# Scores kept in PSUM and masked in place, one PSUM bank for the products with x

**Trace summary.** How to read it: one execution, slowest core, us unless ns; L and a number is a source line. 1 busy time by engine, 2 the same in 40 slices (tenths; PEclk the granted TensorE clock), 3 DMA queues, 4 the chain that set the end, 5 groups by cost and what they waited for, 6 DMA issues and landing times.

```text
span 687.7 us, 10818 instructions
## 1 busy us (share of the span) xinstructions
PE 616.4 (90%) x3504; PEld 433.9 (63%) x3504; DVE 471.9 (69%) x760; ACT 399.4 (58%) x535; POOL 417.0 (61%) x278
## 2 busy tenths in 40 slices
PE   5777989998998989999998989999999899898966
PEld 2555547865676557865686557855687567765735
DVE  8893997179842996279734996289726985288535
ACT  5856764775475754776375745676477555634312
POOL 7846886639781786649671896558763986113401
PEclk9979999999999999999999999999999999999969
DMA  6202200003000300003000300002001004700001
GB/s 237 76 1 61 81 35 2 1 4 110 3 2 4 112 3 3 0 4 110 2 2 4 112 3 3 1 19 95 3 0 34 3 3 90 157 5 0 1 0 62
DMA packets 11984, 24.98 MB, mean 36 GB/s; under 512 B 5912, under 2 KB 9368, under 8 KB 10392
## 3 DMA queue, kind: packets, MB, share of 16 engines
q1 hardware_dynamic: 11928, 24.25, 11.5%
HBM read 22.21 MB, written 2.03 MB: 35 GB/s over the span
## 4 chain that ended last, share of the span: by engine, by line
PE 55%; DVE 29%; issue 8%; ACT 3%; DMA 1%; POOL 1%; DVEq 1%; SPq 1%; ACTq 0%; POOLq 0%
PE proj L431 16%; PE misc L520 15%; DVE conv L984 8%; DVE mix_all L1013 8%; PE yps L491 4%; DVE y_all L1022 4%; PE lmat L431 3%; PE yps L486 3%; DVE xdt L999 3%; PE misc L445 2%; PE lmat L470 2%; PE proj L552 2%; DVE score L1004 1%; PE misc L501 1%; PE misc L456 1%
## 5 line engine op out<-in xcount | busy, mean ns | idle before, releaser
L1374 POOL TENSOR_TENSOR conv<-conv,shifted 128x506 f32<-128x506 f32 x96 | 164.3, 1715 | 118.0 <-DVE conv L984 117.7
L1013 DVE TENSOR_TENSOR mix_all<-mix_all,score 128x768 f32<-128x768 f32 x112 | 133.7, 1194 | 58.2 <-ACT mix_all L846 57.5
L431 PE MATMUL proj<-x_hi,w_hi 128*128 128x512 f32 x280 | 125.1, 447 | 24.8 <-DVE conv L984 22.6
L846 ACT ACTIVATE mix_all<-lmat 128x768 f32<-128x768 f32 x112 | 90.4, 808 | 65.1 <-PE lmat L472 63.2
L984 DVE SCALAR_TENSOR_TENSOR conv<-proj,taps,conv 128x510 f32<-128x510 f32 (+1 forms) x152 | 112.6, 741 | 4.4 <-ACT shifted L813 1.7
L520 PE MATMUL misc<-wo_nw,y_all 128*128 128x256 f32 x448 | 104.4, 383 | 9.4 <-DVE score L1004 9.4
L431 PE MATMUL proj<-x_hi,w_lo 128*128 128x512 f32 x280 | 112.1, 400 | 0.0
L431 PE MATMUL proj<-x_lo,w_hi 128*128 128x512 f32 x280 | 111.5, 398 | 0.0
L802 ACT ACTIVATE conv<-proj,taps 128x512 f32<-128x512 f32 x76 | 59.1, 778 | 77.3 <-PE proj L431 77.2
L520 PEld LDWEIGHTS misc<-wo_nw,y_all 128*128 128x128 f32 x448 | 83.4, 190 | 26.2 <-DVE score L1004 12.6
L1382 POOL TENSOR_TENSOR y_all<-y_all,gate 128x1024 f32<-128x1024 f32 x31 | 73.3, 2364 | 37.0 <-DVE y_all L1022 37.0
(11 more groups left out here) (199 smaller groups left out, 960.3 us busy)
## 6 DMA issues: line engine op xcount, KB each, us to landing
w_raw<-w_in SPq DMA_DIRECT2D x8, 1280.0 KB, 5.5
wo_raw<-w_out SPq DMA_DIRECT2D x8, 512.0 KB, 5.8
conv<-w_v SPq DMA_DIRECT2D x4, 512.0 KB, 8.1
w_raw<-w_o SPq DMA_DIRECT2D x4, 512.0 KB, 16.1
conv<-xT SPq DMA_DIRECT2D x1, 1024.0 KB, 5.0
acc<-x_rows SPq DMA_DIRECT2D x1, 1024.0 KB, 7.3
cs_l<-cs_l_dram SPq DMA_DIRECT2D x64, 9.0 KB
cs_s<-cs_s_dram SPq DMA_DIRECT2D x64, 6.0 KB
```

Of the source, the lines that this page charges most:

```text
L431: mm = pe.matmul(unit_bank(n, u), lhsT=w[:, j, k, :], rhs=x[:, k, half * HALF:(half + 1) * HALF], start=(i == 0), stop=(i == len(parts) - 1))
L846: act.activation(mix_all[:, q % MIXES, :], pair, ACT.Exp, scale=-1.0).then_inc(exp_done, 1)
L1013: dve.tensor_tensor(mix[q % MIXES][:, :, :, :], mix[q % MIXES][:, :, :, :], score[b % 2][:, :].rearrange("p (c l) -> p c l", c=3).unsqueez ...
L1374: pool.tensor_tensor(dst, dst, src, ALU.add).then_inc(conv_done, 1)
```

**Timings so far.**

- median of 3 runs: 691.79 us (691.75 to 695.61)
- profiled execution: 689.43 us, span 687.7 us
- TensorE (PE) busy: 616.4 us, 90%
- VectorE (DVE) busy: 471.9 us, 69%
- GpSimd (POOL) busy: 417.0 us, 61%
- ScalarE (ACT) busy: 399.4 us, 58%
- granted TensorE clock, mean: 0.978
- chain that ended last: PE 55%, DVE 29%, issue 8%, ACT 3%

**Reference program.**

```python
hbc = silu(conv(hbc))                       # 4 taps, per channel
Lmat = exp(_segsum(Abar))                   # per head, masked below the diagonal
scores = einsum('bclhn,bcshn->bhcls', C_c, B_c)
Y_diag = einsum('bhcls,bcshp->bclhp', scores * Lmat, xdt)
...
y = Y + D * x
g = y * silu(gate)
out_norm = g * rsqrt(mean(g * g) + EPS) * norm_weight
out = einsum('bli,di->bld', out_norm, W_out)
```

**Patch.** The SBUF copies of the masked scores are gone. Scores are written to one bank (`score_bank`, once `yps1`), multiplied by the mask in place, and read there by `mixing`. The products with x have one bank (`y_bank`) instead of two in turn. `BESIDE` has the scores of a sequence at its first pair, and the other entries spread anew. For the first pair of a sequence VectorE does `take_score` and `mixing` at the end of its turn instead of `mixing` at its start.

```diff
 BESIDE = [
-    [("x0", 1), ("u", 0)], [("x1", 1), ("u", 1)], [("s", 1)], [("u", 2)],
-    [("x0", 2), ("u", 3)], [("x1", 2), ("u", 4)], [("s", 2)], [("u", 5)],
-    [("x0", 3), ("u", 6)], [("x1", 3), ("u", 7)], [("s", 3)], [("u", 8), ("q", 0)],
-    [("oa", 0), ("ob", 0)], [("u", 9), ("q", 1)], [("oa", 1), ("ob", 1)], [],
+    [("x0", 1), ("u", 0)], [("x1", 1)], [("u", 1)], [("u", 2)],
+    [("s", 1), ("x0", 2)], [("x1", 2), ("u", 3)], [("u", 4)], [("u", 5)],
+    [("s", 2), ("x0", 3)], [("x1", 3), ("u", 6)], [("u", 7)], [("u", 8), ("q", 0)],
+    [("s", 3), ("oa", 0)], [("ob", 0), ("u", 9)], [("q", 1), ("oa", 1)], [("ob", 1)],
 ]
...
+        y_bank, score_bank = yps
...
             def scores(g, k, b):
-                misc_wait(g, "s", b)
+                pe.wait_ge(mix_done, QS * g + PAIRS * b + 1)
...
             def mixed(g, q):
                 pe.wait_ge(mix_done, QS * g + q + 2)
                 pe.wait_ge(y_free, QS * g + q + 1)
-                yp = yps[q % 2]
+                yp = y_bank
...
             def take_score(g, b):
-                dve.wait_ge(misc_ready, misc_no(g, "s", b) + 1)
-                dve.tensor_tensor(score[b % 2][:, :], misc_bank(g, "s", b)[:, 0:BLK], causal[:, :],
-                                  ALU.mult).then_inc(misc_free, 1)
+                dve.wait_ge(score_ready, BATCH * g + b + 1)
+                dve.tensor_tensor(score_bank[:, 0:BLK], score_bank[:, 0:BLK], causal[:, :],
+                                  ALU.mult).then_inc(score_masked, 1)
...
             def mixing(g, q):
-                    score[b % 2][:, :].rearrange("p (c l) -> p c l", c=3).unsqueeze(2).to_broadcast([P, 3, 2, P]),
+                    score_bank[:, 0:BLK].rearrange("p (c l) -> p c l", c=3).unsqueeze(2).to_broadcast([P, 3, 2, P]),
...
             def step(turn, k):
                 for q in range(QS):
-                    mixing(g, q)
+                    own_score = q % PAIRS == 0 and q > 0
+                    if not own_score:
+                        mixing(g, q)
                     if q >= BEHIND:
                         take_y(g, k, q - BEHIND)
...
+                    if own_score:
+                        take_score(g, q // PAIRS)
+                        mixing(g, q)
                 take_y(g, k, QS - 2)
                 take_y(g, k, QS - 1)
+                take(g, BESIDE[QS - 1])
...
-            dve.memset(top[:, :, :], 0.0).then_inc(y_free, 2)
+            dve.memset(top[:, :, :], 0.0).then_inc(y_free, 1)
...
-                    if q == 14:
+                    if q == 15:
                         root(g, 1)
```

More of the change, by code:

```diff
@@ L77 @@
 ROWS = HEAD_ROW[1] + 2 * NPART
-MISC = ([("x0", 0), ("x1", 0), ("s", 0)]
-        + [use for step in BESIDE for use in step if use[0] not in ("u", "ob")] + [("q", 2), ("oa", 2), ("q", 3), ("oa", 3)])
+MISC = ([("x0", 0), ("x1", 0)]
+        + [use for step in BESIDE for use in step if use[0] not in ("u", "s", "ob")] + [("q", 2), ("oa", 2), ("q", 3), ("oa", 3)])
 MISCS = len(MISC)
@@ L84 @@
 LAST_BESIDE = [
[L85 to L88, removed]
+    [("x0", 1)], [("x1", 1)], [], [],
+    [("s", 1), ("x0", 2)], [("x1", 2)], [], [("oa", 0)],
+    [("s", 2), ("x0", 3), ("ob", 0)], [("x1", 3)], [], [("oa", 1)],
+    [("s", 3), ("ob", 1)], [], [], [("oa", 2)],
 ]
 LAST_SUMS = {6: 0, 10: 1, 15: 2}
-LAST_MISC = ([("x0", 0), ("x1", 0), ("s", 0)]
-             + [use for step in LAST_BESIDE for use in step if use[0] not in ("oa", "ob")])
+LAST_MISC = ([("x0", 0), ("x1", 0)]
+             + [use for step in LAST_BESIDE for use in step if use[0] in ("x0", "x1")])
 LAST_AT = {use: i for i, use in enumerate(LAST_MISC)}
@@ L131, in bass_mixer_moe_kernel @@
         mix = [mix_all[:, k, :].rearrange("p (c i l) -> p c i l", c=3, i=2) for k in range(MIXES)]
-        score = [sb(f"score{k}", [P, BLK]) for k in range(2)]
         y_all = sb("y_all", [P, 3, XT * SEQ])
@@ L239, in bass_mixer_moe_kernel @@
         y_free = sem("y_free")
+        score_ready = sem("score_ready")
+        score_masked = sem("score_masked")
         gated = sem("gated")
@@ L298, in sum_bank @@
         def sum_bank(b):
-            return yps[1 if b == 2 else 0][:, SEQ:SEQ + 2]
+            return y_bank[:, SEQ:SEQ + 2]
         seq_sums = yps[1][:, 64:64 + KT * BATCH].rearrange("p (k b) -> p k b", k=KT)
@@ L452, in scores @@
                     pe.wait_ge(silu_done, CONV_T * (g + 1))
-                misc_wait(g, "s", b)
+                    if isinstance(g, int) and g == 0:
+                        pe.wait_ge(v_step, SIM_STEPS)
+                pe.wait_ge(mix_done, QS * g + PAIRS * b + 1)
                 bt, ct = conv_tile(k, XT), conv_tile(k, XT + 1)
                 t0 = b * SEQ
-                pe.matmul(misc_bank(g, "s", b)[:, 0:SEQ], lhsT=bt[:, t0:t0 + P], rhs=ct[:, t0:t0 + SEQ],
+                pe.matmul(score_bank[:, 0:SEQ], lhsT=bt[:, t0:t0 + P], rhs=ct[:, t0:t0 + SEQ],
                           start=True, stop=True)
-                pe.matmul(misc_bank(g, "s", b)[:, SEQ:BLK], lhsT=bt[:, t0 + P:t0 + SEQ],
-                          rhs=ct[:, t0 + P:t0 + SEQ], start=True, stop=True).then_inc(misc_ready, 1)
+                pe.matmul(score_bank[:, SEQ:BLK], lhsT=bt[:, t0 + P:t0 + SEQ],
+                          rhs=ct[:, t0 + P:t0 + SEQ], start=True, stop=True).then_inc(score_ready, 1)
             def differences(g, q):
@@ L1010, in mixing @@
                 if q % PAIRS == 0:
-                    dve.wait_ge(misc_free, misc_no(g, "s", b) + 3)
+                    dve.wait_ge(score_masked, BATCH * g + b + 1)
                 dve.wait_ge(exp_done, QS * g + q + 1)
@@ L1023, in take_y @@
                     out=y[Y_BUF[b]][:, p, :], in0=conv_tile(k, p)[:, b * SEQ:(b + 1) * SEQ], scalar=dnw[k][:, 0, p:p + 1],
-                    in1=yps[q % 2][:, 0:SEQ], op0=ALU.mult, op1=ALU.add)
+                    in1=y_bank[:, 0:SEQ], op0=ALU.mult, op1=ALU.add)
                 ins.then_inc(y_free, 1)
@@ L1046, in take @@
                         take_x(g, b, int(what[1]))
-                    elif what == "s":
-                        take_score(g, b)
                     elif what == "q":
@@ L1087, in last_mixing @@
                         mix[q % MIXES][:, :, :, :], mix[q % MIXES][:, :, :, :],
-                        score[b % 2][:, :].rearrange("p (c l) -> p c l", c=3).unsqueeze(2)
+                        score_bank[:, 0:BLK].rearrange("p (c l) -> p c l", c=3).unsqueeze(2)
                         .to_broadcast([P, 3, 2, P]), ALU.mult).then_inc(mix_done, 1)
@@ L1127, in last_step @@
                 for q in range(QS):
-                    last_mixing(q)
+                    own_score = q % PAIRS == 0 and q > 0
+                    if not own_score:
+                        last_mixing(q)
                     if q >= BEHIND:
@@ L1376, in gate_y @@
             def gate_y(g, b):
-                pool.wait_ge(y_free, QS * g + PAIRS * (b + 1) + 2)
+                pool.wait_ge(y_free, QS * g + PAIRS * (b + 1) + 1)
                 if b % 2 == 0:
@@ L1436, in gate_pair @@
                 b = BATCH - 1
-                pool.wait_ge(y_free, QS * g + PAIRS * b + p + 3)
+                pool.wait_ge(y_free, QS * g + PAIRS * b + p + 2)
                 pool.tensor_tensor(y[Y_BUF[b]][:, p, :], y[Y_BUF[b]][:, p, :],
```

**Outcome.** Slower: a run takes 4.5% more time than it did.

The changed kernel takes 722.36 us (median of 4 runs, 720.79 to 723.24), against 691.77 us for the kernel before, measured on the same chip: a ratio of 1.0448, 95% interval 1.0422 to 1.0473. It is slower by 30.6 us. The profiled execution took 722.59 us, with a span of 720.9 us.

What follows compares the result with a forecast made beforehand. VectorE and TensorE were taken to alternate as the limit. Per group, minus 3, plus 3, plus 2 gave +2 us, halved to +1 for seven groups, plus 2 us for the last: about +9, so 700 us, between 683 and 712.

Steps and rivals of the forecast that it cites:

- The new wait of 2 us at the second output projection: Second projection waits for the bank VectorE empties behind exponential, product and taking: a new 2 us stall per group.
- VectorE catching up during that stall may hide half of it: At the second output projection's stall: net +2 us a group becomes +1 us for each of seven groups.
- The 3 us that a cheaper product gives back in each group: Scores in PSUM make overlap with GpSimd cost nothing; three such products return about 3 us of VectorE time a group.
- the product of 0.95 us that was taken for a free one: Product of the scores read as free of GpSimd overlap, 0.95 us, against 1.92 us for an overlapping one.
- Stalls of about 1 us at three places from the single bank: Waits from one output bank and scores masked before first use: about 1 us at three places, largely spending the 3 us.
- 2 us for the last group: Masking of the scores in the last group, added to the sum as 2 us.
- The strongest way to the other side: VectorE runs ahead, stalls vanish, TensorE's 3 us return in seven groups, near 671 us; faster by over 1%: chance 0.23.

**Why the prediction was wrong.**

The direction was right, the size was not: 700 us was forecast, between 683 and 712, and 722.4 us were measured. The main cause of the 30.6 us is one wait and the slower clock behind it: 14.4 us of waiting and, by the estimate below, about 11 us of slower matmuls. In each of the first seven groups the second output projection must wait 2.06 us until VectorE has taken the first out of the same PSUM bank. With the first output taken ahead of the product that stood before it in VectorE's list, and nothing else altered, the changed kernel fell to 697.0 us; with the late output projections alone put into the old kernel, that rose from 691.3 to 716.3 us.

- *The new wait of 2 us at the second output projection.* The prediction named it, with its place and its chain (exponential, product, taking, then the output), and its length is right: 2.06 us in each of seven groups, 14.4 us in all.
- *The step that failed: "VectorE catching up during that stall may hide half of it, so I take +1 us for each of seven groups".* Next to nothing was hidden: over the seven groups TensorE is idle 48.0 us, against 34.1 with the output taken earlier, so 13.9 of the 14.4 us of waiting remain. Behind that place the old trace, in the group that was read, had TensorE busy in every microsecond to the end of the group, so a wait there moves all that follows. The halving put 7 us where 14 were due.
- *The term that was missing, and the largest: the clock.* The sum put a lower clock at nothing. In six of the seven groups the eight matmuls behind the wait took 2.97 to 3.78 us instead of 1.99, and the granted clock of that stretch was 0.50 to 0.64. Over the seven groups TensorE was busy 511.7 us, against 495.9 with the output taken earlier, at a mean granted clock of 0.97 against 1.00: 15.8 us, more than the wait itself. The eight matmuls themselves make 8.6 us of it (their seven times sum to 22.5 us, less seven times 1.99). By an estimate (busy time, times what the granted clock lacks to 1.00, in the 7 to 8.4 us from each of the waits) about 11 us stand behind the waits. The rest does not: from 228.4 to 236.4 us the granted clock was 0.57 behind a wait of 1.96 us for an exponential, and at the start of the first group 0.58 behind one of 6.0 us for a DMA. With the output taken earlier the first of these has no match, and the start of the first group ran at 0.72, behind a wait of 4.3 us; why they differ stays open.
- *The 3 us that a cheaper product gives back in each group.* The mechanism was right: the product's mean fell from 1194 ns to 952 ns, and VectorE was busy 20.8 us less in the seven groups (363.4 us before, 342.6 after), 3.0 us in each. One reading was not: the product of 0.95 us that was taken for a free one overlapped an add of GpSimd as well, which started 0.17 us later and took 1.92 us. So the overlap could cost either engine, and GpSimd gained too (mean add of the taps 1715 ns before, 1319 after).
- *Stalls of about 1 us at three places from the single bank, which spend those 3 us again.* The size was about right: in the seven groups TensorE waits 15.9 us for the bank, 20 times, and 4.8 us more than before for exponentials, while its waits for taps and scores fall by 19.0 us. With the late output mended, the seven groups took 530.0 us, against 528.5 before.
- *2 us for the last group.* It was more. The rest of the run, from the last scaling of the output weights to the end, takes 100.4 us, against 96.1 before; TensorE's busy time in it is nearly the same, 78.6 and 78.4 us, so the 4.3 us are waiting. In it TensorE waits 6.5 us for the single output bank, 8 times, where the old kernel has no such wait. The 2 us were put down to the masking; what part it has was not tried, and no run shows that term by itself.

By the traces the seven groups took 31.2 us more than before (559.7 against 528.5), where 7 were forecast, and the end 4.3 us more; the part ahead of the groups took 2.3 us less. Of the 24 us that the forecast lacks in the groups, the halving is 7 and TensorE's busy time 16 (511.7 us, against 495.5 before).

The strongest way to the other side, that VectorE runs ahead and the stalls vanish, did not come about: even with the late output mended the kernel is slower by 0.9% (0.6 to 1.2%).

The single bank is the rival cause, and it is no small thing: alone in the old kernel it cost 47.9 us. In the change it is nearly paid for. With the old spreading of conv units and outputs the changed kernel took 724.2 us, though it had no late output, so the new spreading pays for a large part; what the cheaper product pays was not tried by itself. So a part of the change that costs 48 us is not the reason why the change is slower, and a table that is worth 27 us holds the one entry that loses 25.

On the product of the scores, the Trainium skill says ("SBUF — State Buffer", section "Who interferes with whom") that a VectorE instruction with two inputs in SBUF contends with a GpSimd instruction that reads SBUF, and that one with at most one such input, outside the 2-port perf modes, does not. The traces agree: begun beside a running GpSimd instruction, the product took 1.92 us with both inputs in SBUF and 0.95 us with the scores in PSUM.

**What to carry to other kernels.**

When one buffer serves two users in turn, count what stands ahead of its release in the list of the engine that releases it, and not only the release: here 0.87 us of taking stood behind a wait of 3.44 us for something unrelated, and moving it ahead won 25.3 us. A wait put into a stretch where the tensor engine never idles was paid in full here (13.9 of 14.4 us), and the matmuls behind it at a lower clock came on top, about 11 us by the estimate above. A change of several parts is best taken apart in both directions, out of the new kernel and into the old one: the part with the largest price alone (the single bank) was not the one that decided.

**What was not expected of the hardware.**

Behind a wait of 2.06 us in an otherwise full stretch the granted clock fell to 0.50 to 0.64 in six of seven cases; in the seventh, with a wait of the same length that ended at 274.7 us, it stayed at 1.00 and the eight matmuls took 1.99 us. In the old kernel with the late output projections alone, the same wait of 2.06 us was followed by slow matmuls in four of seven cases. So the length of the wait alone does not say whether the clock falls, and what else decides is not shown. The old kernel's seven waits of up to 1.4 us for the scores showed no such drop: from 69 us to the end of the seven groups its granted clock is 1.00. The Trainium skill names two levels for this clock, 1.2 and 2.4 GHz ("TensorE: Matmul & The Clock Gate", "Part 1: The HAM clock gate"). That fits here: the lowest stretch behind a wait had a granted clock of 0.50, and matmuls that take 1.99 us at the full clock took up to 3.78 us.
